# Attention and routed experts: gathers that wait only for the pairs of tiles in use, an expert dispatch ahead of the shared expert's steps, and a last output group of one tile

## The diff under test

- Gathers of chosen rows: VectorE counts how many pairs of each ring position hold choices, GpSimd loads the four counts into registers and waits for that many stores, not for all 16 pairs. Tiles 16 to 31 of the buffer are filled with zeros from a constant tile beforehand, and the stores of pairs 8 to 15 wait for that fill.
- Dispatch: ScalarE's part of the token lookup (`tile_lo`) and TensorE's product for it stand ahead of the shared expert's second half. The gates are computed at that point too, and no longer behind the routed pairs. The second half's down product runs behind the routed pairs and is read from PSUM. Pair 14's result is copied out by ScalarE instead of VectorE.
- Router: the transposes of x go by four units instead of two, and the first half of the attention logits stands ahead of the second attention transposes.
- Output: groups of 4, 3 and 1 token tiles. The last tile's mean is subtracted while ScalarE finds the root, and one operation scales it and adds the residual.

The new semaphores' declarations are left out.

```diff
@@ -48,8 +48,8 @@
     SCALE = 1.0 / float(D) ** 0.5
     WARM_START, WARM_UP, WARM_RANKS, WARM_GATHER, WARM_GATHERED = 13, 9, 5, 4, 5
 
-    GROUP = (NJ - 2) // 2
-    OUT_GROUPS = [slice(0, GROUP), slice(GROUP, NJ - 2), slice(NJ - 2, NJ)]
+    GROUP = NJ // 2
+    OUT_GROUPS = [slice(0, GROUP), slice(GROUP, NJ - 1), slice(NJ - 1, NJ)]
     POOL_GROUP = 1
     ROUND = 1.5 * 2.0 ** 23
     assert (TILES % 2, NJ % 2, PAIRS % RING) == (0, 0, 0)
@@ -105,7 +105,7 @@
         act_t = w_attn[:, 0].rearrange("p c (t i) -> p c t i", t=2)
         silu_t = w_attn[:, 1].rearrange("p c (t i) -> p c t i", t=2)
         x_feat, xn_feat = h_feat, m_feat
-        shared_act = [w_attn[:, n].rearrange("p c d -> p (c d)") for n in range(B)]
+        shared_act = [w_attn[:, 0].rearrange("p c d -> p (c d)"), e_feat[:, 1, 0:S]]
         total = s_feat[:].rearrange("p c (j d) -> p (c j) d", d=D)
         result = e_feat[:].rearrange("p c (j d) -> p (c j) d", d=D)
 
@@ -138,6 +138,14 @@
         before = w_attn[:, 2, 0, 4 * TILES:4 * TILES + E + 1]
         tile_e = w_attn[:, 2, 0, 0:4 * TILES].rearrange("p (n m) -> p n m", m=TILES)
         token_f = w_attn[:, 2, 0, 4 * TILES + 2 * E:5 * TILES + 2 * E]
+        PER_SLOT = PAIRS // RING
+        MIN_STORED = ((K * T) // P + 1) // 2 // RING
+        used = sb("used", [1, RING, PER_SLOT])
+        used_sum = sb("used_sum", [1, RING])
+        used_i = sb("used_i", [1, RING], I32)
+        all_stored = sb("all_stored", [1, RING])
+        zeros = sb("zeros", [P, D])
+        ALWAYS_USED = RING * MIN_STORED
         tile_e_i = sb("tile_e_i", [1, TILES], I32)
         slot_of = sb("slot_of", [P, K, NJ], U32)
         top = sb("top", [P, NJ, 8])
...
@@ -232,8 +241,9 @@
         ranks = ROUTER[:, 2 * NJ * E:3 * NJ * E]
         counts = ROUTER[:, 3 * NJ * E:3 * NJ * E + E]
         tokens = ROUTER[:, 3 * NJ * E + E:3 * NJ * E + E + 2 * TILES]
-        XT_BANKS, XNT_BANKS = [(2, 3), (6, 7)], [(0, 1), (4, 5)]
-        GATE_BANK, UP_BANK, Y_BANKS = [2, 7], [6, 0], [1, 4, 5, 6]
+        XT_UNITS = [(b, c) for b in range(B) for c in range(C)]
+        XT_BANKS, XNT_BANKS = [2, 6, 7, 2], [(0, 1), (4, 5)]
+        GATE_BANK, UP_BANK, Y_BANKS = [2, 7], [6, 0], [1, 4, 4, 5]
 
         def score_bank(which, b, c):
 
@@ -267,10 +277,7 @@
         def add_x1(engine, o):
 
             for j in range(OUT_GROUPS[o].start, OUT_GROUPS[o].stop):
-                if j == NJ - 1:
-                    engine.wait_ge(last_normed, 1)
-                else:
-                    engine.wait_ge(out_normed, j + 1)
+                engine.wait_ge(out_normed, j + 1)
                 engine.tensor_tensor(result[:, j], total[:, j], x_tok[:, j], ALU.add).then_inc(o_ready[o], 1)
 
         block = ctx.enter_context(nc.Block())
@@ -302,6 +309,9 @@
                     sp.dma_start(w_attn[:, 3:5], attn_w[:, 4:6]).then_inc(wrest_in, 16)
             sp.dma_start(w_shared[:], expert_w[:, E, 0:C * GU]).then_inc(shared_in, 16)
             sp.dma_start(w_down[:], expert_w[:, :, C * GU:]).then_inc(down_in, 16)
+            sp.wait_ge(zeros_ready, 1)
+            unused = y_slots.rearrange("(m p) d -> p m d", p=P)[:, 2 * ALWAYS_USED:]
+            sp.dma_start(unused, zeros[:].rearrange("p (o d) -> p o d", o=1).to_broadcast([P, TILES - 2 * ALWAYS_USED, D])).then_inc(y_zeroed, 16)
             for b in range(B):
                 sp.wait_ge(xn_ready, (b + 1) * JB)
                 sp.dma_start(tok_tiles(normed, b * JB, JB), rows[:, b * JB:(b + 1) * JB]).then_inc(normed_out, 16)
@@ -312,9 +322,12 @@
                 sp.dma_start(y_slots.rearrange("(m t p) d -> m p t d", p=P, t=2)[bass.ds(i + p - FIRST, 1)]
                              .rearrange("o p t d -> (o p) t d"), y_tiles[:, p % RING]).then_inc(y_out[p % RING], 16)
 
-            with sp.Fori(0, (PAIRS - FIRST) // RING, 1) as i:
+            with sp.Fori(0, ALWAYS_USED // RING, 1) as i:
                 for u in range(RING):
                     store(FIRST + u, i * RING)
+            sp.wait_ge(y_zeroed, 16)
+            for p in range(ALWAYS_USED, PAIRS):
+                store(p)
             for o, a in enumerate(OUT_GROUPS):
                 sp.wait_ge(o_ready[o], a.stop - a.start)
                 sp.dma_start(tok_tiles(out_rows, a.start, a.stop - a.start), result[:, a]).then_inc(o_out, 16)
@@ -423,14 +436,13 @@
                     if j % 2:
                         last.then_inc(aT_psum, 1)
 
-            def x_transposed(b):
-
-                pe.wait_ge(a_ready, (b + 1) * C)
+            def x_transposed(n):
+
+                b, c = XT_UNITS[n]
                 for j in range(JB):
                     pe.wait_ge(x_in[2 * b + j // (JB // 2)], 16)
-                    for c in range(C):
-                        last = pe.transpose(bank[XT_BANKS[b][c]][:, j * P:(j + 1) * P],
-                                            x_tok[:, b * JB + j, c * P:(c + 1) * P], ident[:])
+                    last = pe.transpose(bank[XT_BANKS[n]][:, j * P:(j + 1) * P],
+                                        x_tok[:, b * JB + j, c * P:(c + 1) * P], ident[:])
                 last.then_inc(xT_psum, 1)
 
             def token_logits(dst, src, b):
@@ -442,12 +454,15 @@
                 last.then_inc(logits_psum, 1)
 
             att_transposed(0, 0)
+            token_logits(att_logits, e_feat, 0)
+            att_transposed(1, 2)
             x_transposed(0)
-            att_transposed(1, 2)
             x_transposed(1)
+            x_transposed(2)
+            pe.wait_ge(xT_ready, 1)
+            x_transposed(3)
+            token_logits(att_logits, e_feat, 1)
             pe.wait_ge(xT_ready, C)
-            token_logits(att_logits, e_feat, 0)
-            token_logits(att_logits, e_feat, 1)
             token_logits(x_logits, x_feat, 0)
             pe.wait_ge(xT_ready, B * C)
             token_logits(x_logits, x_feat, 1)
@@ -533,6 +548,8 @@
             def shared_rows(b):
 
                 pe.wait_ge(shared_ready, b + 1)
+                if b:
+                    pe.wait_ge(act_done, PAIRS)
                 for j in range(JB):
                     dst = bank[Y_BANKS[b * JB // 2 + j // 2]][:, (j % 2) * D:(j % 2 + 1) * D]
                     last = pe.matmul(dst, shared_act[b][:, j * P:(j + 1) * P], w_down[:, E, :], start=True, stop=True)
@@ -559,7 +576,6 @@
             shared_half(0, GATE_BANK[0], 0, shared_gate)
             shared_half(0, UP_BANK[0], 1, shared_up)
             rows_turned(1)
-            shared_half(1, GATE_BANK[1], 0, shared_gate)
 
             pe.wait_ge(tile_lo_ready, 1)
             pe.wait_ge(tile_hi_ready, 1)
@@ -569,12 +585,13 @@
                     last = pe.matmul(tokens, pos_hot[:, :, n], tile_parts[:, n].rearrange("p h m -> p (h m)"),
                                      start=n == 0, stop=n == KJ - 1)
             last.then_inc(token_psum, 1)
+            shared_half(1, GATE_BANK[1], 0, shared_gate)
             shared_half(1, UP_BANK[1], 1, shared_up)
             pe.wait_ge(down_in, 16)
             shared_rows(0)
-            shared_rows(1)
-
-            pe.wait_ge(shared_y, NJ // 2)
+
+            pe.wait_ge(shared_ready, B)
+            pe.wait_ge(shared_y, JB // 2)
             pe.wait_ge(w_lo_pool, E - N_DVE)
             keep_warm(WARM_GATHER)
             turn(FIRST)
@@ -597,6 +614,7 @@
                     turn(p + 2, i)
 
             routed_steps(pe, STEPS_BEFORE, step, STEPS_AFTER)
+            shared_rows(1)
 
 
         @block.scalar
@@ -633,12 +651,12 @@
                     act.activation(rows[:, j], x_tok[:, j], ACT.Identity, bias=ln_t[:, N_FFN, 6, j:j + 1],
                                    scale=ln_t[:, N_FFN, 5, j:j + 1]).then_inc(xn_ready, 1)
 
-            def x_features(b):
-
+            def x_features(n):
+
+                b, c = XT_UNITS[n]
                 act.wait_ge(v_psum, B * C)
-                act.wait_ge(xT_psum, b + 1)
-                for c in range(C):
-                    act.activation(x_feat[:, c, b * S:(b + 1) * S], bank[XT_BANKS[b][c]][:], ACT.Copy).then_inc(xT_ready, 1)
+                act.wait_ge(xT_psum, n + 1)
+                act.activation(x_feat[:, c, b * S:(b + 1) * S], bank[XT_BANKS[n]][:], ACT.Copy).then_inc(xT_ready, 1)
 
             def xn_features(b):
 
@@ -715,13 +733,13 @@
 
             def y_odd(p, i=0):
 
-                if p % 2 == 0:
+                if p % 2 == 0 and p != PAIRS - 2:
                     return
                 u = p % RING
                 act.wait_ge(d_done, i + p + 1)
                 if p >= FIRST + RING:
                     act.wait_ge(y_out[u], 16 * ((p - FIRST) // RING) + i * (16 // RING))
-                act.activation(y_tiles[:, u].rearrange("p t d -> p (t d)"), bank[1][:], ACT.Copy).then_inc(y_done[1], 1)
+                act.activation(y_tiles[:, u].rearrange("p t d -> p (t d)"), bank[p % 2][:], ACT.Copy).then_inc(y_done[p % 2], 1)
 
             roots(1)
             act.wait_ge(col_in, 16)
@@ -743,23 +761,27 @@
             exps(1, 1, ka_psum)
```

(100 more changed lines are left out.)

## What the kernel has to compute

```python
x = hidden_states                                        # (2, 512, 256) float32
x = x + layernorm(attention(layernorm(x)))               # additive attention, cumulative sums over the tokens
x = x + layernorm(ffn(layernorm(x)))

def ffn(x):                                              # xt: (1024, 256)
    probs = softmax(xt @ Wr.T + bias)                    # 16 experts
    topk_val, topk_idx = top_k(probs, 2)
    w = topk_val / (sum(topk_val) + 1e-9)
    y = (silu(xt @ Wg[e]) * (xt @ Wu[e])) @ Wd[e]        # for the two chosen experts e of each token
    routed = sum over the two of w * y
    shared = silu(xt @ sWg) * (xt @ sWu) @ sWd
    return routed + shared
```

## Baseline

| | before |
|---|---|
| median of 3 runs | 170.52 us (169.11 to 170.73) |
| profiled execution, its own time | 170.46 us |
| span of the profiled execution | 168.7 us |
| busy share: TensorE, VectorE, GpSimd, ScalarE | 75%, 59%, 50%, 47% |
| chain that ended last, by engine | PE 58%, POOL 12%, DVE 12%, DMA 7%, issue 6%, ACT 3% |
| chosen rows' gathers (L1168) | 16, of which 8 are `h_feat` and 8 are `m_feat` |

### Its profile

The page is one execution under the profiler, slowest core; times in us unless marked ns, Lnnn a source line. Parts: engine busy times, 40 slices in busy tenths (PEclk is TensorE's granted clock), DMA queues, the critical chain, the costliest instruction groups (busy, mean ns, idle before and its releaser), DMA issues.

```text
span 168.7 us, 2431 instructions
## 1 busy us (share of the span) xinstructions
PE 127.2 (75%) x671; PEld 90.6 (54%) x672; DVE 98.9 (59%) x258; ACT 79.3 (47%) x166; POOL 84.9 (50%) x96
## 2 busy tenths in 40 slices
PE   4899999999969999978898999999999800000000
PEld 1376444434459976535568999998998600000000
DVE  1866585999998829653433535535444321568763
ACT  3064947774833736662534455465455450022141
POOL 7203694999790000032777777777200007777750
PEclk9999999999999655999999999999999985555555
DMA  4992535079800002310343466679986252336313
GB/s 143 300 390 107 186 96 157 14 211 309 299 9 0 6 0 79 106 64 0 93 98 111 109 181 205 173 171 108 130 134 231 93 170 73 114 93 181 99 54 133
DMA packets 15242, 22.05 MB, mean 131 GB/s; under 512 B 1664, under 2 KB 11008, under 8 KB 15232
## 3 DMA queue, kind: packets, MB, share of 16 engines
q1 hardware_dynamic: 12928, 15.63, 28.1%
q0 software_dynamic: 2304, 6.29, 18.4%
HBM read 15.63 MB, written 6.29 MB: 130 GB/s over the span
## 4 chain that ended last, share of the span: by engine, by line
PE 58%; POOL 12%; DVE 12%; DMA 7%; issue 6%; ACT 3%; SPq 0%; DVEq 0%; POOLq 0%
PE bank L481 12%; PE bank L344 10%; PE bank L502 8%; PE bank L440 6%; POOL h_feat L1168 5%; POOL m_feat L1168 4%; PE bank L467 4%; POOL s_feat L1159 3%; DVE p_feat L890 3%; PE bank L384 3%; PE bank L353 2%; PE bank L529 2%; PE bank L363 2%; PE bank L491 2%; DMA s_feat<-normed,token_of 2%
## 5 line engine op out<-in xcount | busy, mean ns | idle before, releaser
L1159 POOL DMA_INDIRECT s_feat<-normed,token_of x32 | 30.7, 961 | 15.2 <-issue 8.8
L923 DVE TENSOR_TENSOR xl<-bank,xh 128x512 fp32r<-128x512 f32 x16 | 11.1, 691 | 22.5 <-ACT xh L699 22.5
L344 PE MATMUL bank<-h_feat,w_attn 128*128 128x512 f32 x48 | 21.3, 592 | 0.0
L1168 POOL DMA_INDIRECT h_feat<-y_slots,slot_of x8 | 8.0, 1005 | 21.9 <-DMA y_slots<-p_feat 19.8
L481 PE MATMUL bank<-w_hi,xh 128*128 x62 | 17.5, 305 | 0.0
L502 PE MATMUL bank<-w_down,act_rows 128*128 x62 | 16.4, 388 | 0.6 <-ACT act_rows L714 0.5
L481 PE MATMUL bank<-w_lo,xh 128*128 x62 | 16.2, 282 | 0.0
L344 PEld LDWEIGHTS bank<-h_feat,w_attn 128*128 128x128 f32 x48 | 9.0, 190 | 11.0 <-issue 10.5
L1118 POOL TENSOR_TENSOR w_lo<-w_stage,w_hi 128x512 fp32r<-128x512 f32 x8 | 10.0, 1269 | 8.6 <-DVE rows L833 8.1
L384 PE MATMUL bank<-ones_bf 128*128 128x512 bf16 x36 | 12.0, 492 | 2.8 <-POOL earlier L1096 2.1
L481 PE MATMUL bank<-w_hi,xl 128*128 x62 | 12.4, 281 | 0.0
(11 more groups left out here) (161 smaller groups left out, 287.6 us busy)
## 6 DMA issues: line engine op xcount, KB each, us to landing
y_slots<-p_feat SPq DMA_DIRECT2D x16, 256.0 KB, 2.7
w_down<-expert_w SPq DMA_DIRECT2D x1, 2176.0 KB, 11.4
w_stage<-expert_w SPq DMA_DIRECT2D x8, 256.0 KB, 3.6
rows<-expert_w SPq DMA_DIRECT2D x8, 256.0 KB, 3.1
x_tok<-x SPq DMA_DIRECT2D x4, 256.0 KB, 3.8
w_attn<-attn_w SPq DMA_DIRECT2D x2, 512.0 KB, 6.6
normed<-rows SPq DMA_DIRECT2D x2, 512.0 KB, 3.0
out<-e_feat SPq DMA_DIRECT2D x2, 384.0 KB, 2.5
```

The lines of the kernel that those rows point to most:

```text
L344: last = pe.matmul(att_bank(pair, oc)[:], w[:, ic, oc * P:(oc + 1) * P], src[:, ic, b * S:(b + 1) * S], start=ic == 0, stop=ic == C - 1)
L923: v.tensor_tensor(xl[:, u].rearrange("p t c s -> p (t c s)"), bank[2 + par][:], xh[:, u].rearrange("p t c s -> p (t c s)").bitcast(F32), A ...
L1159: g.indirect_dma_start(out=x_tiles[:, p % RING, t], out_offset=None, in_=normed, in_offset=bass.IndirectOffsetOnAxis(token_of[:, m:m + 1], ...
L1168: g.indirect_dma_start(out=y_choice[k][:, j], out_offset=None, in_=y_slots, in_offset=bass.IndirectOffsetOnAxis(slot_of[:, k, j:j + 1], 0) ...
```

## Forecast, written ahead of the run

A chain of waits from token lookup through gathers, TensorE's pairs, stores and GpSimd's sixteen gathers to the last output group sets the end. Savings of 6.2 + 2.1 + 0.6 + 0.5 = 9.4 us give 161.1 us, range 158.3 to 164.3.

## Measured

Change in run time: -6.3%.

| | before | after |
|---|---|---|
| median (4 runs each) | 169.81 us (169.01 to 170.73) | 160.65 us (158.14 to 161.02) |
| ratio, 95% interval | | 0.937 (0.922 to 0.952) |
| profiled execution, its own time | 170.46 us | 161.01 us |
| its span | 168.7 us | 159.3 us |

The forecast was 161.1 us, with a range of 158.3 to 164.3. The ratio is taken from the two of the four runs after the change that lie within 1.5% of the fastest (158.14 and 160.29 us), while the other two (161.01, the profiled one, and 161.02) count as slow; by the medians of all runs it is 0.946.

A forecast was written before the change was run, and what follows sets the result against it.

The forecast's parts named there:

- Gathers: First gather of chosen rows, with an estimated 12 of 16 pairs used, starts at 132.9 us; everything behind moves by 6.2 us.
- VectorE catches up: Behind the chosen-row gathers: they take longer than VectorE's sums, so VectorE, busy with pairs until about 135 us, catches up.
- Dispatch: Token lookup: with ScalarE's part first, it follows the one-hot positions; up to 2.6 us saved, 2.1 counted.
- Tail: Last output group: one operation of about 0.5 us replaces its scale and addition; 0.6 us counted as saved.
- Logits: Router: the rearranged logits fill a gap of TensorE, saving 0.5 us.
- Zeros: Buffer fill: 2 MB move at no cost; strongest slower case, delaying the normalised rows' store over 10 us, gives 173 us.

## Looking back

### Why the prediction was right in its sum, and where its terms were off

The cause of the gain is the wait that ends with the pairs in use. Only 12 of the 16 pairs held choices, and with the wait for all 16 put back alone in the changed kernel the first gather of chosen rows came 6.7 us later behind the third pair (50.15 us against 43.50 and 43.40), and the time rose from 160.65 to 165.92 us. The execution that was profiled (164.48 us) started its choice of experts 2.1 us early by a better clock, so its own time shows less than the stretch. The second cause, 3 us, is the token lookup taken out from behind the shared expert's steps: put back alone, the stretch from the choice of experts to the third pair grew from 19.03 and 19.59 to 22.16 us, and the time to 163.25 us, with runs from 161.63 to 165.56. The whole went from 169.81 to 160.65 us.

**Gathers: right.** The step was that 12 of 16 pairs hold rows and that the gathers move by the distance between pair 11's copy and the last one (135.53 - 129.07 = 6.46 us), less 0.3 us for marks. The trace after shows 12 pairs and the stretch shorter by 6.4 us. One error of detail is in it: the way from the awaited copy to the first gather is 2.7 us with the marks in it (126.59 to 129.28), where 3.9 was counted. TensorE took 40.8 us from the third pair to pair 11's copy, against 39.9 before, but the kernel before took 40.9 us when it was executed again. That execution took 50.46 us from the third pair to the first gather, so against it the stretch is 7.0 us shorter.

**VectorE catches up: right.** It was free at 130.1 us and waited for the first rows until 132.31 us.

**Dispatch: right in mechanism, too small in size.** The step counted 2.1 us, the time from the end of the one-hot positions to the end of ScalarE's part (76.55 - 73.98 = 2.6), less a reserve because TensorE might not be free for the first pair. It was 3.1 to 3.4 us. The changed kernel with the router's old order put back is the clean comparison, as its choice of experts began at 66.66 us and that of the kernel before at 66.72, under the same clock: 19.36 us from there to the third pair against 22.45, so 3.1 us. In the changed kernel's own profile VectorE also started the positions earlier, 4.2 us behind the choice against 5.1 and 5.2 in those two. The lookup's product has sixteen parts in two halves, and the first half runs while VectorE still makes the second half of the positions; so the end of the product, not its start, is bound to the positions. The reserve wasn't needed either: the first pair's transposes came 5.5 us behind the first gather of tokens both before (84.60 - 79.14) and after (80.74 - 75.25). TensorE wasn't free any sooner by itself, though. The gate product of the shared expert's second half went behind the lookup, and that half's down product was taken out from there to behind the routed pairs, so the work from the lookup's start to the first pair stayed at 8.0 us. With the gate product back ahead of the lookup and the down product still away it was 7.0 us.

**Tail: wrong.** The step that failed is that the shorter last group and its single last operation save 0.6 us of the time; the sum counted to VectorE's last operation and put GpSimd's drain at nothing. The last operation does end earlier, 26.0 to 26.7 us behind the first gather of chosen rows against 26.8 with the old groups on the same kernel, and SyncE, which waits for the outputs to land, is done 28.2 to 28.8 us behind it against 29.2. But the span doesn't end earlier: 29.3 to 30.0 us against 29.37. GpSimd adds the residual of the group before the last, its queue drains only 4.1 us after that addition, and with the new groups this drain (159.1 us) ends 1.0 us after SyncE (158.1 us), and 0.9 to 1.0 us in the four other executions with these groups. That the drain sets the end is read from the traces; it was not tested by moving the additions.

Part of the earlier end was also lost to a collision. While GpSimd's additions ran, VectorE's subtraction of the mean took 0.63 us and a one-column product 0.64 us. With no GpSimd addition beside them, an operation of the first form took 0.41 us in the kernel before, and the same product on two and three columns 0.16 us. The kernel before, timeline, both of them and the operation that met an addition there:

```profile
162.78 0.51 DVE L817 TENSOR_SCALAR ln_t<-mv 128x2 f32<-128x2 f32 x1
...
163.80 0.16 DVE L823 TENSOR_TENSOR ln_t<-ln_t 128x2 f32<-128x2 f32 x1 [0.51 <-ACT ln_t L612]
...
164.78 0.41 DVE L1082 TENSOR_SCALAR s_feat<-s_feat,ln_t 128x256 f32<-128x256 f32 x1
```

The old groups lose something to the additions too: the 0.51 us of the first line were 0.17 us where no addition ran beside it. So the new groups lose 0.4 us more than the old ones (0.22 + 0.48 against 0.34). The Trainium skill ("SBUF — State Buffer", section "SBUF: two separate sides") says that VectorE and GpSimd share a pair of ports as an exclusive lock, taken by GpSimd's instruction and by one of VectorE's that has two inputs in SBUF or runs in a 2-port mode: whoever starts first keeps it for its whole instruction. By that rule the product, with its two inputs in SBUF, waits for an addition to end, and the trace agrees: it ended at 155.04 us, right behind the last addition (155.02), with 0.48 us of excess. For the subtraction, which has one such input, the trace shows 0.22 us of excess under additions of 0.7 us each, and whether the lock is its cause isn't shown.

**Logits: not settled.** The step was 0.5 us from a gap filled on TensorE. The median didn't move when the old order was put back (160.69 against 160.65 us), and what the new order gives depends on the clock. In the execution whose clock stayed full until the logits were done they were ready at 58.59 us, 3.2 us earlier than with the old order (61.7 to 61.8 in three executions, all with the clock low over the logits). In the two whose clock was low from about 51 to 54.5 us they came at 61.86 and 62.29 us. The gap that the order fills is real: between 48 and 50 us TensorE was busy for 0.99 us before and for 1.87 us after. But the two other executions, at 59.83 and 60.46 us, show that the end of the logits is drawn anew each time, and what the order alone is worth at an equal clock stays open.

**Zeros: right.** The strongest way to end slower was that the fill delays the normalised rows' store. That store landed in 2.9 us, as before (3.0). No kernel without the fill was run, so that it costs nothing elsewhere isn't shown.

The sum came out at 9.4 us of span, as forecast, because dispatch was 1.3 us larger than counted in this profile, gathers 0.2 us larger, and tail and logits together 1.5 us smaller. The large term and its mechanism held; that the total matched to the tenth is luck, as errors of 1.3 and 0.2 us one way and 1.5 us the other cancelled.

### What to carry to other kernels

Where a buffer is sized for the worst routing, count what the data uses and let the consumer wait for that much: each pair of the four that the last gathers no longer waited for was worth 1.7 us here, at the price of four register loads in idle time and 0.5 us of marks. Find operations that feed a long serial chain but stand in program order behind work that feeds nothing soon, and size their gain by where the chain's next product can end, not where it can start. When an engine's last operation moves later, look at how long its queue takes to drain before you count a gain at the end of the program.

### What the runs showed of the hardware

- The same code on the same data got its full TensorE clock over different stretches. Five executions of identical code, TensorE busy in all, came to the logits' first use between 58.59 and 62.29 us. The granted clock was always one of two levels, 1.00 (2.4 GHz) or 0.50 (1.2 GHz), or a mean of both where a stretch holds the change. The Trainium skill ("TensorE: Matmul & The Clock Gate", Part 1) has the clock at one of these two levels, with a third only where three cores of a die are busy, and says that one kernel can show differing numbers of slow matmuls from run to run; the traces agree. The same place puts the penalty of the ramp, the slow matmuls until the clock first rises, under 1% of a typical span. Here the clock fell in mid-kernel, and the executions differed by 3.7 us of 160, 2.3%.
- GpSimd's queue took 4.0 to 4.1 us to drain after its last operation, in three different kernels (the kernel before, the changed one, and the changed one with the old output groups).
- A store of a pair (256 KB) took 2.9 us to land in the median, but up to 10.3 us late in the pairs, where the DMA engines' busy share was 0.7 to 1.1 in most stretches between 114 and 126 us. It shows in the marks: the one for pair 8 came at 125.54 us, though that pair's store was issued at 118.24. It cost nothing, since pair 11's store, issued at 126.62, was the last awaited and landed in 2.1 us. What slows the transfers there was not tested.
